# A two-layer graph transformer on one core: a folded attention matrix, a reordered turn with a deeper ring, and VectorE's turns written out

### What does this kernel compute?

```python
edge_index = jnp.stack([src, dst])
xn = _layernorm(x)
x = x + L0_gnn(xn, edges, W) + L0_mix(xn)       # edge sums; linear attention
x = x + L0_ffn(_layernorm(x))                   # 8 experts, top 2
xn = _layernorm(x)
x = x + L1_gnn(xn, edges, ...) + L1_mix(xn)     # GCN and head; attention and MLP
x = x + L1_ffn(_layernorm(x))                   # 6 experts of three layers, top 2

# the attention of layer 0 (q and k are elu(.) + 1, by heads)
kv = einsum('blhd,blhe->bhde', k, v)
k_sum = k.sum(axis=1)
qkv = einsum('blhd,bhde->blhe', q, kv)
normalizer = einsum('blhd,bhd->blh', q, k_sum) + 1e-06
out = (qkv / normalizer[..., None]).reshape(b, l, 256)
return out @ wo + bo
```

### Which lines change?

- Layer 0's attention: the block-diagonal matrix `kvd` is multiplied once with the output weights `wo` (two steps on TensorE and two copies on ScalarE, in the lead). VectorE divides the queries `qf` by the norm, and the product with the folded weights gives y; `o_tensor` and `o_vector` are gone. The addition of y (`y_vector`) stands ahead of the turn's last expert product and no longer behind it.
- Layer 1: the ring of one-hot matrices has four slots and is built three slots ahead (layer 0 stays at three and two). VectorE's slots around the MLP are spread (1, 3, 2) in place of (2, 4, 0). TensorE does the router's hidden product behind slots 2 and 3 of the turn, ahead of its wait for the layer norm, and waits for the previous turn's last addition only ahead of the MLP's first product.
- VectorE's turns of both layers are written out by a Python loop in place of the hardware loop; TensorE and ScalarE keep theirs.

```diff
-RINGS = 3
-AHEAD = 2 * BATCH
+RINGS = (3, 4)
+AHEAD = 3 * BATCH
...
         chain.link(nc.vector.tensor_scalar(rn, halves(3), 1e-6, None, ALU.add))
         nc.vector.reciprocal(rn, rn).then_inc(s["rn"], 1)
-
-    def o_vector(dve, g):
-        dve.wait_ge(s["o"], g + 1)
         dve.wait_ge(s["rn"], g + 1)
-        nc.vector.tensor_tensor(oT, halves(3), rn, ALU.mult).then_inc(s["oT"], 1)
+        nc.vector.tensor_tensor(oT, qf, rn, ALU.mult).then_inc(s["oT"], 1)
...
-    def o_tensor(pe, g):
-        pe.wait_ge(s["rn"], g + 1)
+    def fold_tensor(pe, part):
+
+        if part == 0:
+            pe.wait_ge(s["diag"], 4)
+        else:
+            pe.wait_ge(s["kvo_sb"], 1)
         for h in range(2):
-            last = nc.tensor.matmul(ps[:, 3, h * GN:(h + 1) * GN], kvd[:, h, :], qf[:, h, :], start=True, stop=True)
-        last.then_inc(s["o"], 1)
+            if part == 0:
+                last = nc.tensor.transpose(ps[:, 4, h * P:(h + 1) * P], kvd[:, h, :], m.ident[:, :])
+            else:
+                last = nc.tensor.matmul(ps[:, 4, h * D:(h + 1) * D], kvd[:, h, :], m.w[:, 4, h, :], start=True, stop=True)
+        last.then_inc(s["kvo"], 1)
...
@@ second_tensor (layer 1)
-            pe.wait_ge(e["added"], turns * (E1 + 1))
...
         pe.wait_ge(s["hT"], 2 * g + 2)
+        if turns is not None:
+            pe.wait_ge(e["added"], turns * (E1 + 1))
         for o in range(6):
...
@@ VectorE's turn
-                mix["second_vector"](dve, g + 1, lambda n: [slot(i) for i in ((0, 1), (2, 3, 4, 5), ())[n]])
+                mix["second_vector"](dve, g + 1, lambda n: [slot(i) for i in ((0,), (1, 2, 3), (4, 5))[n]])
...
-                    elif n == 7:
-                        beside["o_vector"](dve, g + 2)
+                    elif n == 8:
+                        beside["y_vector"](dve, g + 2, g * 2 + 5)
...
-            if beside and fed:
-                beside["y_vector"](dve, g + 2, g * 2 + 5)
...
-        with dve.Fori(1 if beside else 0, fed) as g:
-            chain.begin(g - 1 if beside else g, steps)
-            turn(g, False)
-            chain.end(fed - 1 if beside else fed)
+        if group_part:
+            for g in range(1 if beside else 0, fed):
+                turn(g, False)
+        else:
+            with dve.Fori(0, fed) as g:
+                chain.begin(g, steps)
+                turn(g, False)
+                chain.end(fed)
...
@@ TensorE's turn
-            if mix and not last_turn:
-                mix["second_tensor"](pe, g + 1, lambda n: [slot(i) for i in ((0,), (1,), (2, 3), (4,), (), (), (5,), ())[n]], g)
-            pe.wait_ge(s["xT"], g + 1)
-            pe.wait_ge(s["cT"], g)
-            if layer == 1:
+
+            def router_hidden():
+
+                pe.wait_ge(s["xT"], g + 1)
+                pe.wait_ge(s["cT"], g)
                 for h in range(2):
                     last = nc.tensor.matmul(ps[:, 1, 16:16 + GN], rw[:, h, :], xT[:, h, :], start=h == 0, stop=h == 1)
                 last.then_inc(s["rh"], 1)
+
+            if mix and not last_turn:
+                def between(n):
+                    for i in ((0,), (1,), (2, 3), (4,), (), (), (5,), ())[n]:
+                        slot(i)
+                    if n == 2:
+                        router_hidden()
+
+                mix["second_tensor"](pe, g + 1, between, g)
...
-                    elif step == 6:
-                        beside["o_tensor"](pe, g + 2)
                     elif step == 7:
                         beside["y_tensor"](pe, g + 2)
```

More of the change, by code:

```diff
@@ L46 @@
 SLOTS = PER // BATCH
-RINGS = 3
-HOT = RINGS * (BATCH + 2)
-AHEAD = 2 * BATCH
+RINGS = (3, 4)
+HOT = max(RINGS[0] * (BATCH + 2), RINGS[1] * BATCH)
+AHEAD = 3 * BATCH
 HALF_WINDOWS = NW // 2
-assert GR * CW * P >= E and (GR - 1) * CW * P < E and PER % LONG == 0 and SLOTS % RINGS == 0
+assert GR * CW * P >= E and (GR - 1) * CW * P < E and PER % LONG == 0 and SLOTS % RINGS[0] == 0 and SLOTS % RINGS[1] == 0
 assert WG == SLOTS and all(hi <= 8 or lo >= 8 for lo, hi in WINDOWS) and WINDOWS[HALF_WINDOWS][0] == 8
@@ L1090, in q_vector @@
             nc.vector.tensor_scalar(qe[:, h, :], halves(3)[:, h, :], bq[h], 0.0, ALU.add, ALU.min).then_inc(s["qm"], 1)
-        dve.wait_ge(s["o"], g)
+        dve.wait_ge(s["oT"], g)
         for h in range(2):
@@ L1136, in q_scalar, with fold_scalar @@
         nc.scalar.activation(qe, qe, ACT.Exp).then_inc(s["qe"], 1)
+    def fold_scalar(act, part):
+        act.wait_ge(s["kvo"], part + 1)
+        to = kvd if part == 0 else m.w[:, 4, :, :]
+        nc.scalar.copy(to, ps[:, 4, 0:to.shape[1] * to.shape[2]].rearrange("p (h e) -> p h e", h=2)).then_inc(s["kvo_sb"], 1)
     def start_tensor(pe):
@@ L1185, in norm_tensor @@
         last.then_inc(s["norm"], 1)
-    def o_tensor(pe, g):
-        pe.wait_ge(s["rn"], g + 1)
-        for h in range(2):
-            last = nc.tensor.matmul(ps[:, 3, h * GN:(h + 1) * GN], kvd[:, h, :], qf[:, h, :], start=True, stop=True)
-        last.then_inc(s["o"], 1)
+    def fold_tensor(pe, part):
[3 more added lines that the diff above has]
+            pe.wait_ge(s["kvo_sb"], 1)
+        for h in range(2):
+            if part == 0:
[3 more added lines that the diff above has]
+        last.then_inc(s["kvo"], 1)
     def y_tensor(pe, g):
         pe.wait_ge(s["oT"], g + 1)
+        pe.wait_ge(s["kvo_sb"], 2)
         for k in range(2):
@@ L1200, in mix0_beside @@
             "diag_vector": diag_vector, "xn_vector": xn_vector, "q_vector": q_vector, "qf_vector": qf_vector,
-            "norm_vector": norm_vector, "o_vector": o_vector, "y_vector": y_vector, "rows_scalar": rows_scalar,
+            "norm_vector": norm_vector, "fold_scalar": fold_scalar, "y_vector": y_vector, "rows_scalar": rows_scalar,
             "exp_scalar": exp_scalar, "xT_scalar": xT_scalar, "q_scalar": q_scalar, "start_tensor": start_tensor,
             "rows_tensor": rows_tensor, "kv_tensor": kv_tensor, "sum_tensor": sum_tensor, "turn_tensor": turn_tensor,
-            "q_tensor": q_tensor, "norm_tensor": norm_tensor, "o_tensor": o_tensor, "y_tensor": y_tensor}
+            "q_tensor": q_tensor, "norm_tensor": norm_tensor, "fold_tensor": fold_tensor, "y_tensor": y_tensor}
 def mix1(nc, m, s, chain):
@@ L1751, in group_sums @@
     BUILT = 2 if layer == 0 else 0
+    rings = RINGS[layer]
+    ahead = rings - 1
     PRODUCTS, HOTS = BATCH + BUILT, BATCH + 2 * BUILT
@@ L1810, in build @@
         if not new:
-            dve.wait_ge(summed, f * (SLOTS * PRODUCTS) + (LEAD + (slot + 1 - RINGS) * PRODUCTS))
+            dve.wait_ge(summed, f * (SLOTS * PRODUCTS) + (LEAD + (slot + 1 - rings) * PRODUCTS))
         elif BUILT:
-            dve.wait_ge(summed, LEAD - 2 * RINGS + 2 * slot + 2)
+            dve.wait_ge(summed, LEAD - 2 * rings + 2 * slot + 2)
         for j in range(BATCH):
             at = bass.ds(f * PER + (slot * BATCH + j), 1)
-            nc.vector.tensor_scalar(m.long_hot[:, slot % RINGS * PRODUCTS + j, :], m.iota[:, 0:T], m.lew[:, at, 0],
+            nc.vector.tensor_scalar(m.long_hot[:, slot % rings * PRODUCTS + j, :], m.iota[:, 0:T], m.lew[:, at, 0],
                                     m.lew[:, at, 1], ALU.is_equal, ALU.mult).then_inc(hot_ready, 1)
         for i in range(BUILT):
-            place(bass.ds(f * (2 * WG) + (WG + slot * 2 + i), 1), slot % RINGS * PRODUCTS + BATCH + i, (2 * slot + i) % 6)
+            place(bass.ds(f * (2 * WG) + (WG + slot * 2 + i), 1), slot % rings * PRODUCTS + BATCH + i, (2 * slot + i) % 6)
     def add(dve, f, k):
@@ L1834, in vector @@
             add(dve, f, 0)
-        build(dve, f, slot + AHEAD // BATCH, first and slot + AHEAD // BATCH < RINGS)
+        build(dve, f, slot + ahead, first and slot + ahead < rings)
     def part_of_block(pe, i, ring, spot, hots):
@@ L1861, in tensor @@
                 pe.wait_ge(added, f * 2 + (n // CAP - 1))
-            nc.tensor.matmul(m.ps[0:T, 6 + k, 0:width], m.long_hot[:, slot % RINGS * PRODUCTS + j, :], m.long_rows[:, n % LONG, 0:width],
+            nc.tensor.matmul(m.ps[0:T, 6 + k, 0:width], m.long_hot[:, slot % rings * PRODUCTS + j, :], m.long_rows[:, n % LONG, 0:width],
                              start=n % CAP == 0, stop=n % CAP == CAP - 1).then_inc(summed, 1)
@@ L1877, in tensor @@
                 pe.wait_ge(marks["blocks_out"], f * 4 + (2 + 2 * k + c // 8))
-            part_of_block(pe, c, slot % RINGS * PRODUCTS + BATCH + i, (2 * slot + i) % 6,
+            part_of_block(pe, c, slot % rings * PRODUCTS + BATCH + i, (2 * slot + i) % 6,
                           f * (SLOTS * HOTS) + (LEAD_HOTS + slot * HOTS + BATCH + 2 * (i + 1)))
@@ L1914, in start_vector @@
     def start_vector(dve, slots=2 * SLOTS, beside=None):
-        for b in range(AHEAD // BATCH):
+        for b in range(ahead):
             build(dve, 0, b, True)
@@ L2309, in along @@
                         beside["norm_vector"](dve, g)
-                    if k == 3:
-                        beside["o_vector"](dve, g)
                     if k == 4:
```

(21 more changed lines are left out.)

### What did one profiled run look like?

How to read it: one execution, slowest core, us unless ns; L and a number is a source line. 1 busy time by engine, 2 the same in 40 slices (tenths; PEclk the granted TensorE clock), 3 DMA queues, 4 the chain that set the end, 5 groups by cost and what they waited for, 6 DMA issues and landing times. The chain is left out here.

```text
span 4962.1 us, 81947 instructions
## 1 busy us (share of the span) xinstructions
PE 4567.0 (92%) x23804; PEld 3952.4 (80%) x23804; DVE 2915.2 (59%) x9378; ACT 934.9 (19%) x1916; POOL 2695.3 (54%) x2741
## 2 busy tenths in 40 slices
PE   7997778899999999999999899999999999999997
PEld 6887667788888888888888678878787878888886
DVE  5979944677667677767776444444444443444442
ACT  0000021122212112112112022222222222222222
POOL 4766422566666666666662666555555555555630
PEclk7979999999999999999999999999999999999998
DMA  3000041333333333333331533232323333232320
GB/s 90 1 1 1 7 140 40 92 105 101 103 103 101 102 104 101 103 101 101 102 102 54 159 93 101 88 100 87 98 90 97 91 93 96 89 98 88 94 72 8
DMA packets 208070, 421.43 MB, mean 85 GB/s; under 512 B 63810, under 2 KB 124386, under 8 KB 207714
## 3 DMA queue, kind: packets, MB, share of 16 engines
q0 software_dynamic: 115200, 314.73, 21.8%
q1 hardware_dynamic: 85169, 77.10, 5.0%
q10 hardware_dynamic: 7344, 26.12, 1.5%
HBM read 372.46 MB, written 45.31 MB: 84 GB/s over the span
## 5 line engine op out<-in xcount | busy, mean ns | idle before, releaser
L1785 POOL DMA_INDIRECT gather_region<-table,idx_stage x2400 | 2297.8, 957 | 1555.9 <-PE ps L1862 692.2
L1862 PE MATMUL ps<-gather_region,acc 128*125 128x257 f32 (+1 forms) x4800 | 1203.1, 394 | 78.2 <-DVE acc L1816 71.9
L1862 PEld LDWEIGHTS ps<-gather_region,acc 128*125 128x125 f32 x4800 | 913.8, 194 | 236.3 <-DVE acc L1816 83.4
L2649 PE MATMUL ps<-work,acc 128*128 128x250 f32 x4000 | 907.1, 376 | 4.4 <-ACT work L2497 4.4
L1816 DVE TENSOR_SCALAR acc<-iota_free,gather_region 128x125 f32<-128x125 f32 x2416 | 681.2, 358 | 319.0 <-issue 134.2
L2649 PEld LDWEIGHTS ps<-work,acc 128*128 128x128 f32 x4000 | 750.5, 191 | 86.0 <-ACT work L2497 3.6
L2412 DVE SCALAR_TENSOR_TENSOR x_res<-ps,work,x_res 125x256 f32 (+1 forms) x700 | 303.7, 475 | 645.3 <-PE ps L273 643.9
L2497 ACT ACTIVATE work<-ps,col_bias 128x250 f32<-128x250 f32 x1000 | 414.4, 466 | 1419.7 <-PE ps L2649 1419.2
L273 PE MATMUL ps<-acc,work 128*125 128x256 f32 x2800 | 660.8, 379 | 0.0
L273 PEld LDWEIGHTS ps<-acc,work 128*125 128x125 f32 x2800 | 525.5, 188 | 75.1
L409 POOL TENSOR_TENSOR acc<-acc 128x900 f32<-128x900 bf16 (+1 forms) x228 | 373.3, 1659 | 219.6 <-PE ps L659 178.7
(11 more groups left out here) (307 smaller groups left out, 3813.5 us busy)
## 6 DMA issues: line engine op xcount, KB each, us to landing
gather_region<-table,idx_stage POOLq DMA_INDIRECT x2400, 2.8
window_blocks<-gather_region SPq DMA_DIRECT2D x102, 250.0 KB, 2.2
gather_region<-window_blocks ACTq DMA_DIRECT2D x51, 500.0 KB, 3.9
table<-work SPq DMA_DIRECT2D x50, 250.0 KB
x_res<-in_x SPq DMA_DIRECT2D x5, 1250.0 KB
acc<-table SPq DMA_DIRECT2D x25, 250.0 KB
out<-x_res SPq DMA_DIRECT2D x25, 250.0 KB
acc<-in_L_ffn_expert_w SPq DMA_DIRECT2D x3, 1536.0 KB
```

The lines of the kernel that those rows point to most:

```text
L1785: nc.gpsimd.indirect_dma_start(out=m.long_rows[:, n % LONG, 0:D], out_offset=None, in_=m.table[layer], in_offset=bass.IndirectOffsetOnAxis ...
L1862: nc.tensor.matmul(m.ps[0:T, 6 + k, 0:width], m.long_hot[:, slot % RINGS * PRODUCTS + j, :], m.long_rows[:, n % LONG, 0:width], start=n % ...
L2649: last = nc.tensor.matmul(ps[:, bank, o * GN:(o + 1) * GN], w[:, at + e, h, o * P:(o + 1) * P], of[:, h, :], start=h == 0, stop=h == 1)
```

### How fast was the old version?

| | |
|---|---|
| time, median of 3 runs | 4968.11 us (4956.14 to 4982.83) |
| profiled execution's own time | 4963.8 us |
| its span | 4962.1 us |
| TensorE matmul (PE) busy | 4567.0 us, 92% |
| TensorE weight load (PEld) busy | 3952.4 us, 80% |
| VectorE (DVE) busy | 2915.2 us, 59% |
| GpSimd (POOL) busy | 2695.3 us, 54% |
| ScalarE (ACT) busy | 934.9 us, 19% |
| mean granted TensorE clock | 0.959 |

### What was expected?

The prediction took TensorE to bound both layers. It counted 5 us in 23 turns of layer 0 (115 us) and 3 us in 23 of layer 1 (70 us), 185 us in all, giving 4785 us, range 4710 to 4865 us.

### Faster or slower?

The changed kernel takes 4682.43 us (median of 4 runs, 4677.40 to 4697.43) beside 4972.08 us for the kernel before (median of 4 runs, 4956.14 to 4982.83).

A forecast was written before the change was run, and what follows sets the result against it.

The forecast's parts named there:

- the loop's head makes VectorE late: VectorE idles 2.8 us at each loop trip's head in layer 0; in layer 1 "issue" costs 4.7 us a turn, mostly there.
- the fold drops a product worth 1.0 us and frees y's operand: Layer 0: one product fewer, 1.0 us a turn; y's operand gets three steps of lead, ending a 1.0 us wait.
- layer 0, dropped product: Layer 0's turn on TensorE: the product no longer done was said to save 1.0 us a turn.
- layer 0, TensorE's idle time: Layer 0's turn: TensorE's waits of 2.5 us for the first one-hot matrices and 1.0 us for y's operand would go.
- layer 0, slow clock: Layer 0's turn: if clock dips go with the waits, up to 2% of a turn, 1.4 us, comes back.
- layer 0, discount ("5.9 us; I count 5 us"): Layer 0's turn: the terms sum to 5.9 us, but only 5 us a turn was counted.
- layer 1, wait for the layer norm: Layer 1's turn: TensorE's wait of 2.3 us a turn for the layer norm should go.
- layer 1, other idle time: Layer 1's turn: about 0.7 us of TensorE's idle time besides the layer norm's wait may go too.
- layer 1, slow clock: Layer 1's turn: about 1 us of clock may come back once the waits go.
- layer 1, discount ("4 us; I count 3 us"): Layer 1's turn: the terms sum to 4 us, but only 3 us a turn was counted.
- The way to the other side: Both layers: fetching the longer program stalls VectorE 10 us a turn, costing 230 us, about 5010 us; held unlikely, slower 0.04.

### Why was the prediction wrong in its size and right in its direction?

**Main cause.** TensorE bounds both layers, and at a few places in each turn it stood waiting for VectorE, with the clock at its lower level behind many of these waits (19 such stretches in 22 turns of each layer). The change removes nearly all of this. In the 22 turns of layer 0 TensorE idled 79.5 of 1641.4 us before and not at all in the 1494.4 us after; in those of layer 1 it idled 91.3 of 1858.9 us before and 2.1 of 1726.9 us after; the granted clock went from 0.98 to 1.00. So a turn of layer 0 went from 74.6 to 67.9 us, of which 0.9 us is the dropped product, and a turn of layer 1 from 84.5 to 78.5 us; 22 turns of each make 279 us of the profiled span. VectorE's written-out turns alone took 193 of the 290 us (4779.5 against 4972.6 us); fold and order with the hardware loop kept took 183 us (4790.0 us). They overlap by 86 us: both take away most of layer 1's wait for the layer norm, and in layer 0 the fold and the order alone already shorten the wait for the one-hot matrices from 2.6 to 1.9 us and leave 8 slow stretches of 19.

**That the loop's head makes VectorE late: right.** VectorE idled 2.8 us at the head of each trip in layer 0 and mostly 4.1 to 4.6 us in layer 1. With the turns written out and nothing else changed, the first one-hot matrices and the layer norm stopped TensorE no more. With two turns in a trip only every second turn kept its wait.

**That the fold drops a product worth 1.0 us and frees y's operand: right.** With the turns written out and y's product moved one step later, but no fold, a turn of layer 0 took 68.8 us; the whole change takes 67.9 us, so the product is worth 0.9 us. Written out and without that move it took 69.9 us, so the wait for the operand cost 1.1 us.

**The step that failed: three sizes in the sum.** The mechanism was right; three terms were too small, the discounts, layer 1's other idle time and the slow clock. The terms, in us a turn, with what the 22 turns of each layer measured:

| term | predicted | measured |
|---|---|---|
| layer 0, dropped product | 1.0 | 0.9 |
| layer 0, TensorE's idle time | 3.5 | 3.6 |
| layer 0, slow clock | 1.4 | 2.2 |
| layer 0, discount ("5.9 us; I count 5 us") | -0.9 | 0 |
| layer 1, wait for the layer norm | 2.3 | 2.1 |
| layer 1, other idle time | 0.7 | 1.9 |
| layer 1, slow clock | 1.0 | 2.0 |
| layer 1, discount ("4 us; I count 3 us") | -1.0 | 0 |
| sum, layer 0 and layer 1 | 5.0 and 3.0 | 6.7 and 6.0 |

The measured row of the clock is what is left of a turn's gain behind the other rows. The terms miss 4.7 us over a turn of each layer, 103 us in 22 turns, and that is about the whole distance from 4785 to 4682 us. (The prediction took a turn at 72 us in layer 0, by the counts of waits; the time stamps give 74.6 us. This changes little.)

**The discounts, 1.9 us of the 4.7.** No row stood behind them; they supposed that some of the idle time would turn up at another place. None did: VectorE began the matrices at the head of layer 0's turn 3.1 us before TensorE came, and TensorE was full.

**"About 0.7 us of the other idle time" in layer 1, 1.2 us too small.** TensorE idled 4.2 us a turn there, 2.1 us of it for the layer norm. Nearly all of the rest went too: 0.1 us a turn is left. About 1 us of it was the wait for the previous turn's last addition, at the head of the turn; I had read the change's move of that wait and not priced it. Written out without that move a turn took 80.4 us, with it 78.4 us.

**"Up to 2% of a turn, 1.4 us" and "1 us" of clock, 1.8 us too small in all.** I took the price from a mean of 0.98, rounded to two places. The rows behind a wait give most of it directly: eight instructions in 3.56 us that take 1.90 us at full clock, and with the next group 1.8 us more than at full clock. Where it falls, a slow stretch costs 1.7 to 1.8 us, and 19 of them in 22 turns make 1.5 us a turn. What made up the other 0.5 to 0.7 us is not shown.

**The way to the other side, a longer program whose fetch stalls VectorE: it did not come.** The written-out turns are fetched too, 38 packets of the instruction queue in 22 turns of layer 0 where the loop took 130, but VectorE did not stop for them: its "issue" idle time at the head of a turn of layer 0 went from 2.8 us in every turn to none, and 0.2 us of it is left in all 22 turns. With the hardware loop it is the loop's head that stops VectorE, and a fetch packet starts inside each of these gaps.

**What did not matter.** In layer 1 the ring of four, the spread slots and the router's earlier product brought nothing once the turns were written out and the one wait was moved: 78.4 us a turn without them and 78.5 us with them. Nor did the earlier place of y's addition in layer 0: without it, TensorE was already full. Whether they matter with the loop kept was not tried apart from each other.

### What carries over to other kernels?

Where one engine is the bound and idles in short waits, add up the waits, and the slow stretch behind them from rows at both speeds, and count all of it if the late engine has slack in the rows; a discount needs a row too. Price every wait that the change moves, the small ones as well. When two parts of a change cure the same wait, their gains do not add: 193 and 183 us made 290 us. A hardware loop of long trips cost the engine that runs it some microseconds at each head here (2.8 us in layer 0, mostly 4.1 to 4.6 us in layer 1), and this is paid in the time of the kernel only where another engine then waits; two turns a trip (4718.9 us with the rest of the change, against 4790.0 us with one and 4682.4 us written out) and a moved wait are cheap ways toward the same end.

### What did the runs show of the hardware that was not expected?

- Equal waits have two prices. With TensorE waiting 0.98 us at the head of each turn, the clock fell behind one and not behind the next, and turns of 79.4 and 81.1 us nearly alternated (12 falls in 22 turns); waits of 1.96 and 1.93 us gave 3.69 and 2.00 us for the same eight instructions. What decides it was not settled.
- With VectorE in a hardware loop, code is fetched in every trip: 130 packets of the instruction queue in 22 trips of layer 0 and 110 in layer 1, where the same turns written out took 38 and 26. Over the whole program that is 287, 217 and 108 packets with one, two and all turns in a trip, and 1.46 MB less when written out. In layer 0 one of the packets starts inside each of VectorE's 21 gaps at a trip's head.
- The gap at the head of VectorE's trips differs with the loop's contents: 2.8 us in layer 0 before, 3.5 us with fold and order in the same loop. Why was not tried.
